# Order of work on ScalarE and VectorE in a two-layer attention kernel on eight cores

### What does this kernel compute?

```python
def _cross_attention(q_in, kv_in, wq, bq, wk, bk, wv, bv, wo, bo, bias_k, bias_v):
    qh = (q_in @ wq + bq).reshape(b, q_len, H, K)
    kh = (kv_in @ wk + bk).reshape(b, t, H, K)
    vh = (kv_in @ wv + bv).reshape(b, t, H, K)
    kh = concatenate([kh, broadcast(bias_k)], axis=1)
    vh = concatenate([vh, broadcast(bias_v)], axis=1)
    logits = einsum('bqhk,bthk->bhqt', qh, kh) / sqrt(K)
    weights = softmax(logits, axis=-1)
    ctx = einsum('bhqt,bthk->bqhk', weights, vh).reshape(b, q_len, H * K)
    return ctx @ wo + bo

x = x + _cross_attention(_layer_norm(x, ...), xf_1, ...)      # layer 1
x = x + _cross_attention(_layer_norm(x, ...), xf_2, ...)      # layer 2
h = _layer_norm(x, ln_mlp_scale, ln_mlp_offset)
x = x + gelu(h @ w_fc1 + b_fc1) @ w_fc2 + b_fc2
# then: grouped-query attention (32 heads of 8, 8 key heads) on x, residual, layer norm
```

### What does the change do?

On ScalarE, `weights_hi(G + 3)` is called ahead of the key eviction `key_hi(G + 2)` in groups 2 to 6, where it stood behind it. In group 7, the last of layer 1, `weights_hi(10)` is called behind `turned_out(7)`, the copy of the turned probabilities out of PSUM, where it stood ahead of it. Groups 0, 1 and 8 to 15 keep their order. On VectorE, the add of the grouped bias (`kvn`) moves from the end of group 8 to behind `row_max(9)`, the first thing in group 9. No instruction is added or removed.

```diff
@@ act, loop over G @@
                 if G == 0:
                     value_weights_hi(2)
                     key_weights_hi(3)
+                if 1 < G < NG - 1:
+                    for J in early_splits(G):
+                        weights_hi(J)
                 for kind, J in mid:
                     if kind == "K":
                         key_hi(J)
+                if G == 1:
+                    for J in early_splits(G):
+                        weights_hi(J)
+                turned_out(G)
                 if G == 0:
-                    turned_out(G)
                     output_weights_hi(G)
                     value_weights_hi(3)
-                if G < NG:
-                    for J in early_splits(G):
-                        weights_hi(J)
-                if G:
-                    turned_out(G)
-                if G >= NG:
+                if G >= NG - 1:
                     for J in early_splits(G):
                         weights_hi(J)
                 if G == NG - 1:
@@ dve, loop over G @@
                 row_max(G)
+                if G == NG + 1:
+                    dve.wait_ge(gkv_done, 1)
+                    dve.wait_ge(rows_in, 16)
+                    row = rows[:, R_BKV:NROWS].rearrange("p (o c) -> p o c", o=1).to_broadcast([P, TC, KVW])
+                    dve.tensor_tensor(kvn[:, :, :], Vb[:, :, 0:KVW], row, ALU.add).then_inc(kvn_ready, 1)
...
-                if G == NG:
-                    dve.wait_ge(gkv_done, 1)
-                    dve.wait_ge(rows_in, 16)
-                    row = rows[:, R_BKV:NROWS].rearrange("p (o c) -> p o c", o=1).to_broadcast([P, TC, KVW])
-                    dve.tensor_tensor(kvn[:, :, :], Vb[:, :, 0:KVW], row, ALU.add).then_inc(kvn_ready, 1)
```

### Where does the old version spend its time?

The page is one execution under the profiler, slowest core; times in us unless marked ns, Lnnn a source line. Parts: engine busy times, 40 slices in busy tenths (PEclk is TensorE's granted clock), DMA queues, the critical chain, the costliest instruction groups (busy, mean ns, idle before and its releaser), DMA issues.

```text
span 159.6 us, 3625 instructions; the slowest of 8 cores (157.0 to 159.6 us)
## 1 busy us (share of the span) xinstructions
PE 148.9 (93%) x1248; PEld 137.7 (86%) x1248; DVE 103.6 (65%) x327; ACT 104.7 (66%) x289; POOL 79.6 (50%) x81
## 2 busy tenths in 40 slices
PE   6669999999999999999999999999999999699990
PEld 5449999999999998899998999999988998466750
DVE  0082897788687587366588667967744008999853
ACT  3331769775956859626377787786526757999930
POOL 2046092834716447893519555992005999900001
PEclk9986999999999999999999999999999999999997
DMA  4899999999863749980693433149200000000000
GB/s 141 194 299 323 318 283 283 303 310 319 306 194 146 273 80 332 282 312 6 192 326 115 131 126 76 65 148 355 94 0 4 0 0 2 2 4 0 4 0 33
DMA packets 9090, 25.48 MB, mean 160 GB/s; under 512 B 1136, under 2 KB 1520, under 8 KB 8816
## 3 DMA queue, kind: packets, MB, share of 16 engines
q1 hardware_dynamic: 9072, 25.25, 49.6%
HBM read 25.12 MB, written 0.13 MB: 158 GB/s over the span
## 4 chain that ended last, share of the span: by engine, by line
PE 75%; ACT 10%; DVE 5%; DMA 4%; issue 3%; POOL 1%; SPq 0%; POOLq 0%; ACTq 0%; DVEq 0%
PE Ob L1082 9%; PE Qb L1045 8%; ACT wqo_ring L700 5%; PE Kb L987 4%; PE PTb L1068 4%; PE Kb L988 4%; PE Kb L989 4%; DMA small<-small_dram 4%; PE Vb L987 4%; PE Vb L989 4%; PE Vb L988 4%; PE Sb L987 3%; PE Wb L987 2%; PE Sb L989 2%; PE Sb L988 2%
## 5 line engine op out<-in xcount | busy, mean ns | idle before, releaser
L404 POOL TENSOR_TENSOR wkvl<-wkv_ring,wkvh 128x1024 fp32r<-128x1024 f32 (+1 forms) x15 | 32.8, 2186 | 39.5 <-ACT wkvh L557 33.1
L594 ACT ACTIVATE prob<-Sb,nmax 128x257 f32<-128x257 f32 x32 | 14.9, 473 | 14.1 <-DVE nmax L740 14.1
L536 ACT ACTIVATE keys_hi<-Kb 128x512 fp32r<-128x512 f32 x16 | 9.7, 605 | 13.6 <-PE Kb L989 12.0
L987 PE MATMUL Vb<-wkvh,cTl 128*128 128x256 f32 x60 | 17.9, 299 | 0.0
L1045 PE MATMUL Qb<-hT,wqo_ring 128*128 128x128 f32 x128 | 17.7, 284 | 0.0
L987 PE MATMUL Kb<-cTh,wkvl 128*128 128x256 f32 x60 | 17.6, 293 | 0.0
L1082 PE MATMUL Ob<-PT,values 128*128 128x128 f32 x124 | 16.8, 278 | 0.4 <-ACT PT L602 0.3
L988 PE MATMUL Kb<-cTl,wkvh 128*128 128x256 f32 x60 | 16.9, 281 | 0.0
L989 PE MATMUL Kb<-cTh,wkvh 128*128 128x256 f32 x60 | 16.8, 281 | 0.0
L988 PE MATMUL Vb<-wkvl,cTh 128*128 128x256 f32 x60 | 16.8, 280 | 0.0
L1045 PEld LDWEIGHTS Qb<-hT,wqo_ring 128*128 128x128 f32 x128 | 16.6, 200 | 0.2
(11 more groups left out here) (199 smaller groups left out, 444.8 us busy)
## 6 DMA issues: line engine op xcount, KB each, us to landing
wkv_ring<-wkv_dram SPq DMA_DIRECT2D x12, 768.0 KB, 5.8
wqo_ring<-wq_dram SPq DMA_DIRECT2D x16, 256.0 KB, 6.1
wqo_ring<-wo_dram SPq DMA_DIRECT2D x16, 256.0 KB, 5.5
wkv_ring<-w_dram SPq DMA_DIRECT2D x2, 1024.0 KB, 8.5
wkv_ring<-wkv_dram SPq DMA_DIRECT2D x7, 256.0 KB, 7.7
wkv_ring<-wkv_dram SPq DMA_DIRECT2D x2, 512.0 KB, 7.5
rows<-rows_dram SPq DMA_DIRECT2D x1, 704.0 KB, 8.2
gw<-gw_dram SPq DMA_DIRECT2D x1, 640.0 KB, 6.8
```

The costliest lines, as they stand in the source:

```text
L404: pool.tensor_tensor(wkvl[i][:, part], wkv[J % RAW_KV][:, part], wkvh[i][:, part].bitcast(F32), ALU.subtract).then_inc(wkv_lo, 1)
L594: act.activation(prob[:, h, :], Sb[h][:, 0:T1], ACT.Exp, bias=nmax[:, h:h + 1], accum_out=sums[:, h:h + 1]).then_inc(exp_done, 1)
L987: pe.matmul(out, w_lo, m_hi, start=first, stop=False)
```

### How long did it take before?

| | before |
|---|---|
| time, median of 3 runs | 160.03 us (159.98 to 161.62) |
| profiled execution: its own time, span of the slowest core | 161.42 us, 159.6 us |
| spans of the eight cores | 157.0 to 159.6 us |
| TensorE busy, share of the span | 148.9 us, 93% |
| ScalarE, VectorE, GpSimd busy | 104.7, 103.6, 79.6 us |
| TensorE busy from 20 to 59 us | 39.00 of 39.00 us |
| from 59 to 65 us | 5.62 of 6.00 us |
| from 65 to 79 us | 13.93 of 14.00 us |
| from 79 to 86 us | 6.61 of 7.00 us |
| from 86 to 114 us | 28.00 of 28.00 us |

### What happened to the run time?

The kernel now needs 5.1% more time.

| | before | changed |
|---|---|---|
| median time | 160.16 us (6 runs) | 168.50 us (6 runs, 168.12 to 168.94) |
| ratio to before | | 1.051, 95% interval 1.048 to 1.054 |
| slowest core's span in the profiled execution | 159.6 us | 167.1 us |

The changed kernel is 8.3 us slower; 160.0 us (159.2 to 160.8) had been forecast. The page of the changed kernel begins with its span, then has the busy times of the engines and the granted clock of TensorE in 40 slices; the last line is from its list of costliest groups (busy time, mean ns of one | idle time before).

The account below looks back on a forecast made before the run. TensorE was taken to bound the kernel where the change acts, busy 39.00 of 39.00 us from 20 to 59 us. The terms summed as +0.4 - 0.4 = 0, giving 160.0 us, range 159.2 to 160.8 us.

Parts of the forecast that it names:

- Earlier rounding in groups 2 to 5 buys nothing, since TensorE is busy 39.00 of 39.00 us: Groups 2 to 5: TensorE is busy throughout from 20 to 59 us, so rounding earlier on ScalarE gains nothing there.
- In group 6 the weighted sums no longer wait, 0.4 us gained: Group 6: the sums' 0.26 us wait for the turned probabilities' copy and the pipeline refill go, about 0.4 us gained.
- Layer 2 starts 0.4 us later, since group 7's split comes later: Layer 1's end: job 10's split comes 0.9 us later, TensorE idles about 0.9 us at the normalization, layer 2 starts 0.4 us later.
- In group 9 the moved bias gives 0.4 us back: Group 9: the grouped add leaves the path to the row maximum, TensorE's 0.39 us wait for probabilities nearly vanishes, 0.4 us back.

### Why was the prediction wrong: a collision of two engines, not a wait?

**Main cause.** The change was forecast at 160.0 us and measured 168.5 us. The earlier rounding on ScalarE in groups 2 to 6 also starts GpSimd's split of the weights earlier (it waits for the rounding), and there it meets `wol`, the subtraction on VectorE that makes the low part of the output weights. Both read two tensors in SBUF. The split, 0.09 to 0.10 us ahead, took its 2.37 us, and `wol` took 2.83 us instead of 0.68. From group 2 to group 7 this made 7.7 us in the two profiled executions. With the subtraction replaced by an instruction that reads one SBUF tensor, at the same place, the kernel took 161.83 us, against 168.59 us for the changed kernel on the same chip, on which the kernel before took 160.44: 6.8 of 8.2 us are this collision. With `wol` merely placed 0.6 us earlier on VectorE, ScalarE keeping the new order, the kernel was at 1.002 times the kernel before; with the new order of groups 2 to 6 alone it was at 1.037, and with those groups put back and the rest of the change kept, at 1.006.

The Trainium skill, on its page "SBUF — State Buffer", section "Who interferes with whom", has this rule: a VectorE instruction with two SBUF inputs contends with a GpSimd instruction that reads SBUF, and the one that loses blocks until the other is through. The traces agree: `wol` with two SBUF inputs ended 0.54 us behind the split; an instruction with one SBUF input in its place kept 0.675 us, and evictions with an input in PSUM kept 0.68 us beside the split.

**"Earlier rounding in groups 2 to 5 buys nothing, since TensorE is busy 39.00 of 39.00 us": the step that failed.** Nothing to gain was read as nothing to lose, and the cost was put at nothing without a look at the other engines; it was 7.7 us. The prediction looked at who waits for the rounding, and at ScalarE's idle 1.7 us in front of the key eviction, and stopped at the instruction that moved. It did not ask what the moved instruction releases: GpSimd's split moves with it, onto other work of VectorE. In the trace of the kernel before, group 4, the rounding started at 46.42 us, and in its new place it could start when ScalarE was through with the output weights, at about 44.1 us: 2.3 us earlier. `wol` had run from 45.14 to 45.82 us and the split had started at 47.55 us; 2.3 us earlier is 45.25, in the middle of `wol`. These numbers stood in the timeline before. They tell that the two meet, not which one loses: by this estimate `wol` would have been 0.11 us ahead, and in the changed kernel the split was 0.09 us ahead.

The trace of the kernel before also had small meetings of this kind. In group 1 the split started at 27.95 us, 0.40 us behind a `wol` of 0.68 us, and took 2.52 us instead of 2.37; in group 9 a `wol` started at 86.61 us, 0.15 us behind another subtraction of GpSimd, and took 0.87 us instead of 0.68.

**Why it was not a small cost.** A group took 6.5 us, set by TensorE, and VectorE sat idle for 0.74 us of it in front of the low part of the keys. `wol` grew by 2.15 us, and that slack went first: from the start of `wol` to the start of the keys' low part it was 1.42 us before and 2.75 us after, 1.33 us more. So a group took 7.82 us, now set by the chain that runs from the exponentials over `wol` and the row maximum back to the exponentials of the next group (ScalarE waits 3.32 us for the maximum each time). On the slowest core both the split and `wol` start a fixed time behind the exponentials of their group, 3.60 and 3.69 us, so a core that had lost once lost in every further group. Of 80 core spans of the changed kernel 74 were 165.2 to 167.3 us. In 6 the span was 158.6 to 159.9 us; in the one of these whose trace was kept, `wol` had won in all five groups, the split took 2.79 to 2.96 us, and a group still took 6.5 us. Winning didn't always last: with the new order of groups 2 to 6 alone, on another chip, `wol` won on two cores in groups 2 and 3 and lost from group 4 on. A kernel that needs all eight cores pays for the losers.

**"In group 6 the weighted sums no longer wait, 0.4 us gained": right.** It couldn't be seen in the changed kernel, where the sums of group 6 stand behind a wait of 0.98 us for the probabilities. With `wol` placed ahead of the split TensorE no longer waited for the turned probabilities of group 6: the sums started 1.66 us behind the key eviction instead of 2.08. About 0.3 us of it was left at the sums of group 7, and the next stage took it back.

**"Layer 2 starts 0.4 us later, since group 7's split comes later": right in kind, too small.** The chain was as forecast: rounding behind the copy, split of job 10 later, then without a gap to the power, the normalization, and TensorE waiting. With `wol` placed ahead of the split TensorE waited 0.84 us there, against the 0.9 forecast. The stretch from the key eviction of group 6 to the exponentials of group 8 was 20.8 us, against 19.7 before: +1.1 us instead of +0.4. The split of job 10 came 1.1 us later against that eviction, not 0.9. And a term was missing: the low part of the keys of job 10 stands behind the normalization on VectorE, and the next key job waited another 0.36 us for it. Before, that job started 0.15 us after this low part was done, and so it did with `wol` ahead of the split; it had no slack.

**"In group 9 the moved bias gives 0.4 us back": right.** From the exponentials of group 8 to those of group 10 the changed kernel took 9.65 us instead of 10.17, and the move of the bias alone gave 0.6 us (0.9965 times the kernel before, 0.994 to 0.999).

**The sum.** In the profiled pair: 7.7 us in groups 2 to 7, +1.55 us at the layer's end, -0.5 us in group 9, +0.1 us behind it, and -1.3 us ahead of group 2, which is no effect of the change. The layer's end has 0.4 us more than the 1.1 us above in the changed kernel. There TensorE stood idle for 2.9 us up to 69.54 us, waiting for the probabilities of group 7, and its granted clock was 0.50 from 70 to 72 us, the lower of its two levels (1.2 GHz), with 12 matmuls in these 2 us. Core 2 of the same execution had the same wait of 2.9 us, kept a granted clock of 1.00, had 19 matmuls from 70 to 72 us and took 18.79 us for the layer's end, where the slowest core took 19.20: so these 0.4 us go with the clock. With the collision out, +1.1 and -0.5 make +0.6 us. The kernel with the one-input instruction was 1.4 us over the kernel before (0.9 to 1.9), and its core spans moved by 0.7 (medians 158.6 and 157.9 us); where the rest of it sits was not found. The kernel with `wol` ahead of the split, on another chip, was 1.002 times the kernel before (0.999 to 1.005), that is 0.1 us less to 0.9 us more.

### What carries over to other kernels?

When an instruction moves, follow it over its semaphore to the engine that it releases, and lay the released instruction over the timeline of VectorE or GpSimd at its new time. Here a VectorE and a GpSimd subtraction that each read two SBUF tensors must not overlap unless the one that loses has slack for the whole length of the other, and with starts 0.1 us apart a plan can't tell which one that is. Where TensorE is full, such a move had nothing to give (a group took 6.5 us with it and without it), and it could still push the other engines past their slack. Moving one instruction by 0.6 us took the loss away: an eviction with an input in PSUM stood beside the split in its place.

### What did the runs show of the hardware?

- A VectorE subtraction of 128x512 with two SBUF inputs took 2.83 us when a GpSimd subtraction of 128x1024 had started 0.10 us ahead, and 0.68 us when none ran beside it; the other way round GpSimd's took 2.79 to 2.96 us instead of 2.37.
- With the split recorded 0.02 to 0.04 us ahead in their first losing group, `wol` lost on all eight cores of the kernel with the new order in groups 2 to 6 alone (it took 2.88 to 2.93 us). With the split 0.03 us ahead it won once, on a core of the changed kernel (30.74 and 30.77 us). So the recorded order doesn't tell the winner of so close a meeting; at 0.09 us and more it did in every trace that was read.
- In the changed kernel such a meeting gives two well separated times of a core with the same program, 158.6 to 159.9 and 165.2 to 167.3 us, and the spans of all cores show this where the slowest core's page can't.
